# Five sampling points moved from gathers to dense sums, and the dense chunks regrouped over a tile's sixteen steps

**Profiler page.** How to read it: one execution, slowest core, us unless ns; L and a number is a source line. 1 busy time by engine, 2 the same in 40 slices (tenths; PEclk the granted TensorE clock), 3 DMA queues, 4 the chain that set the end, 5 groups by cost and what they waited for, 6 DMA issues and landing times.

```text
span 3507.6 us, 50507 instructions
## 1 busy us (share of the span) xinstructions
PE 2375.8 (68%) x14856; PEld 2115.1 (60%) x14856; DVE 1849.4 (53%) x4230; ACT 987.1 (28%) x3062; POOL 1718.8 (49%) x1805
## 2 busy tenths in 40 slices
PE   1466766677666777766676777766677666677857
PEld 1365666666665666666665666666666656666746
DVE  3444555555555555554555555555555555554525
ACT  1122222322322232232222332222222222223433
POOL 5555555445454544545455454545445454554004
PEclk6678778788877777887778788777778777877858
DMA  8411111111111111111111111111111111111120
GB/s 165 148 42 45 49 45 48 39 45 49 46 48 41 45 41 45 50 46 47 42 47 41 44 49 46 47 42 47 36 40 44 41 43 41 44 38 38 44 76 24
DMA packets 224927, 175.14 MB, mean 50 GB/s; under 512 B 151061, under 2 KB 188522, under 8 KB 224860
## 3 DMA queue, kind: packets, MB, share of 16 engines
q0 software_dynamic: 58112, 119.47, 11.7%
q1 hardware_dynamic: 166748, 54.84, 6.7%
HBM read 144.72 MB, written 30.18 MB: 50 GB/s over the span
## 4 chain that ended last, share of the span: by engine, by line
another core or an unknown queue 37%; PE 22%; issue 17%; DVE 16%; ACT 5%; DVEq 1%; ACTq 1%; DMA 0%; POOL 0%; POOLq 0%; SPq 0%
PE Y L1700 4%; PE DGB L1588 4%; DVE made L1052 4%; PE DGB L1639 3%; PE Z L1687 2%; DVE got L1142 2%; ACT hid L1464 2%; PE N L1816 2%; DVE acc L1226 1%; PE Y L1749 1%; DVE mv_p L1066 1%; PE CV L1562 1%; ACT L1449 1%; PE N L1798 1%
## 5 line engine op out<-in xcount | busy, mean ns | idle before, releaser
L870 POOL DMA_INDIRECT got<-patches,rank x1728 | 1643.8, 951 | 1482.0 <-PE DGB L1639 825.4
L1052 DVE TENSOR_TENSOR made<-TW,tent 128x1152 f32<-128x1152 f32 x512 | 692.7, 1354 | 721.3 <-remote 595.7
L1588 PE MATMUL DGB<-ident,made 128*128 128x128 f32 x4608 | 779.6, 320 | 222.2 <-issue 135.4
L1588 PEld LDWEIGHTS DGB<-ident,made 128*128 128x128 f32 x4608 | 664.6, 170 | 267.0 <-issue 212.5
L1639 PE MATMUL DGB<-ident,got 128*128 128x128 f32 x1728 | 343.7, 355 | 272.7 <-DVE got L1142 165.0
L1639 PEld LDWEIGHTS DGB<-ident,got 128*128 128x128 f32 x1728 | 281.1, 187 | 315.2 <-issue 272.9
L1464 ACT ACTIVATE hid<-Z,b 128x128 f32<-128x128 f32 x1024 | 290.2, 380 | 498.8 <-remote 426.3
L1700 PE MATMUL Y<-w,hid 128*128 128x128 f32 x2048 | 332.2, 308 | 121.3 <-ACT hid L1464 72.0
L1687 PE MATMUL Z<-xt_m,w 128*128 128x128 f32 x2048 | 328.8, 299 | 98.7 <-issue 95.8
L1700 PEld LDWEIGHTS Y<-w,hid 128*128 128x128 f32 x2048 | 298.8, 218 | 149.0 <-issue 120.1
L1394 ACT ACTIVATE spread<-DGB 128x256 f32<-128x256 f32 x256 | 98.9, 386 | 954.9 <-remote 570.4
(11 more groups left out here) (278 smaller groups left out, 2731.5 us busy)
## 6 DMA issues: line engine op xcount, KB each, us to landing
got<-patches,rank POOLq DMA_INDIRECT x1728
vwin<-vpad SPq DMA_DIRECT2D x320, 40.0 KB
patches<-arena SPq DMA_DIRECT2D x92, 96.0 KB
sorted_rows<-KT SPq DMA_DIRECT2D x8, 645.0 KB
w<-in_L_ffn_w SPq DMA_DIRECT2D x2, 2048.0 KB
patches<-w SPq DMA_DIRECT2D x24, 128.0 KB, 3.7
vpad<-vt SPq DMA_DIRECT2D x128, 16.0 KB
out<-rec SPq DMA_DIRECT2D x32, 64.0 KB
```

Of the source, the lines that this page charges most:

```text
L870: pool.indirect_dma_start(out=got[:, q, j * PATCH:(j + 1) * PATCH], out_offset=None, in_=patches[0:(q + 1) * PATCHES, :] if first else tab ...
L1052: v.tensor_tensor(made[:, n % MADE, :].rearrange("p (k y x) -> p k y x", k=K, y=CHUNK), weighed.rearrange("p (k y) -> p k y", k=K)[:, :, c ...
L1588: ins = pe.matmul(DGB[:, n % 2 * P:(n % 2 + 1) * P], made[:, n % MADE, k * P:(k + 1) * P], ident[:, :], is_transpose=True, start=(k == 0), ...
```

**Old kernel.**

- time before, median of 3 runs: 3497.48 us (3494.67 to 3501.89)
- the profiled execution: 3509.43 us
- its span: 3507.6 us
- TensorE matmuls, weight loads: 2375.8 us (68%), 2115.1 us (60%)
- VectorE, ScalarE, GpSimd: 1849.4 us (53%), 987.1 us (28%), 1718.8 us (49%)

**Task.**

```python
samp = gather(y0, x0) * (wy0 * wx0)[..., None] + gather(y0, x0 + 1) * (wy0 * wx1)[..., None] \
     + gather(y0 + 1, x0) * (wy1 * wx0)[..., None] + gather(y0 + 1, x0 + 1) * (wy1 * wx1)[..., None]
return jnp.einsum('bhwgkc,bhwgk->bhwgc', samp, weights)
...
out = out.reshape(b_, h_, w_, G * C)
return out @ out_w + out_b
```

**Modification.** Five of the sixth group's nine points leave the gathers and become a third dense group of five points, again in 8 chunks. A tile so has 49 gathered points and 24 chunks. The two full groups' 16 chunks are done two a step in steps 0 to 7, the small group's 8 chunks one a step in steps 8 to 15. `made` gets a third buffer, and the value tables one more group of channels. The diff, cut to its core:

```diff
-QJ = K
+KD = 5
+POINTS_OF = [K] * (NQ - 1) + [K - KD]
+DENSE_OF = [K, K, KD]
+DENSE_AT = [KD, KD + K, 0]
+BLOCK_OF = [1, 2, 0]
...
-DC = (G - DG) * C
+CHUNKED = len(DENSE_OF) * CHUNKS
+DC = (G - DG + 1) * C
...
-MADE = 2
+MADE = 3
...
+                def chunks(s):
+                    a, b = (2 * s, 2 * s + 2) if final or s < 8 else (s + 8, s + 9)
+                    return range(min(a, CHUNKED), min(b, CHUNKED))
...
                 def flow(s):
-                    if s == 2:
+                    if s == 0:
+                        dense("apart", i, 1)
...
+                    if s == 4 and len(DENSE_OF) > 2:
+                        dense("apart", i, 2)
...
                     if s == 15 and not final:
                         dense("weigh", i + 1, 0)
                         places("blend", i + 1)
...
-                    elif s < 15 and not (final and s > 10):
-                        dense("make", i, s + 1)
...
+                        dense("make", i + 1, 0)
+                        dense("make", i + 1, 1)
+                    elif s < 15:
+                        for n in chunks(s + 1):
+                            make(n)
                     if s in at:
                         conv("mix", i, at.index(s))
+                    mine = list(chunks(s))
                     if s - 1 in at:
...
+                    for k, n in enumerate(mine):
+                        dense("sum", i, n, None if k else freed_by(s))
+                        if n % 2:
+                            dense("copy", i, n // 2)
...
-                    for j in range(QJ):
-                        at = q * QJ + j
+                    for j in range(POINTS_OF[q]):
+                        at = q * K + j
...
-                    for k in range(K):
+                    points = DENSE_OF[n // CHUNKS]
+                    for k in range(points):
                         ins = pe.matmul(DGB[:, n % 2 * P:(n % 2 + 1) * P], made[:, n % MADE, k * P:(k + 1) * P],
```

More of the change, by code:

```diff
@@ L182, in build @@
         rank = sb("rank", [P, SRING, GJ], U32)
-        spot = sb("spot", [P, SRING, 3, 2 * K])
+        spot = sb("spot", [P, SRING, 3, sum(DENSE_OF)])
         mv_p = sb("mv_p", [P, NT, 2])
         rs_p = sb("rs_p", [P, NT])
-        got = sb("got", [P, NQ, QJ * PATCH])
-        tent = [sb(f"tent{g}", [P, 2, K, W]) for g in range(2)]
+        got = sb("got", [P, NQ, K * PATCH])
+        tent = [sb(f"tent{g}", [P, 2, n, W]) for g, n in enumerate(DENSE_OF)]
         made = sb("made", [P, MADE, K * P])
-        spread = sb("spread", [P, 2 * CHUNKS, P])
+        spread = sb("spread", [P, CHUNKED, P])
         v_dense = sb("v_dense", [P, NT, DC])
@@ L302, in build @@
         tokens_out = sem("tokens_out")
-        got_q = [Landed(sem(f"got_{q}"), QJ, ahead=0) for q in range(NQ)]
+        got_q = [Landed(sem(f"got_{q}"), POINTS_OF[q], ahead=0) for q in range(NQ)]
         setup = sem("setup")
@@ L314, in build @@
         place_t = Steps(sem("place_t"), "xT offs")
[L315 to L320, removed]
+        tent_v = [Steps(sem(f"tent{g}_v"), "apart weigh") for g in range(len(DENSE_OF))]
+        tent_s = [Steps(sem(f"tent{g}_s"), "abs tent") for g in range(len(DENSE_OF))]
+        dense_v = Steps(sem("dense_v"), " ".join(f"m{n}" for n in range(CHUNKED)))
+        dense_t = Steps(sem("dense_t"), " ".join(f"k{n}" for n in range(CHUNKED)))
+        dense_s = Steps(sem("dense_s"), "s0 s1 now " + " ".join(f"s{n}" for n in range(2, CHUNKED // 2)))
+        look_t = Steps(sem("look_t"), " ".join("ABC"[:len(DENSE_OF)]))
         look_s = Steps(sem("look_s"), "out")
@@ L366, in slot, with freed_by, make @@
                 at = MIXED if not final else (1, 4, 6, 9, 11, 13)
+                def chunks(s):
+                    a, b = (2 * s, 2 * s + 2) if final or s < 8 else (s + 8, s + 9)
+                    return range(min(a, CHUNKED), min(b, CHUNKED))
+                def freed_by(s):
+                    return (conv_s.done(f"c{NQ - 1}", i - 1) if s == 0 else
+                            conv_s.done(f"c{at.index(s - 2)}", i) if s - 2 in at else None)
+                def make(n):
+                    if n in (CHUNKS, 2 * CHUNKS):
+                        dense("weigh", i, n // CHUNKS)
+                    dense("make", i, n)
                 def flow(s):
-                    mixed = (conv_s.done(f"c{NQ - 1}", i - 1) if s == 0 else
-                             conv_s.done(f"c{at.index(s - 2)}", i) if s - 2 in at else None)
+                    if s == 0:
+                        dense("apart", i, 1)
                     if s == 2:
-                        dense("apart", i, 1)
-                    if s == 3:
                         dense("now", i, None, i + TB - 1 if val else last)
-                    if s == 7:
-                        dense("weigh", i, 1)
+                    if s == 4 and len(DENSE_OF) > 2:
+                        dense("apart", i, 2)
                     if s == 10 and not final:
@@ L381, in flow @@
                         places("blend", i + 1)
-                    if final and 7 <= s <= 10:
-                        dense("make", i, 2 * s - 6)
-                        dense("make", i, 2 * s - 5)
-                    elif s < 15 and not (final and s > 10):
-                        dense("make", i, s + 1)
-                    elif not final:
                         dense("make", i + 1, 0)
+                        dense("make", i + 1, 1)
+                    elif s < 15:
+                        for n in chunks(s + 1):
+                            make(n)
                     if s in at:
                         conv("mix", i, at.index(s))
+                    mine = list(chunks(s))
                     if s - 1 in at:
[L392 to L400, removed]
+                        conv("gather", i, at.index(s - 1), mine[0] if mine else CHUNKED)
+                    for k, n in enumerate(mine):
+                        dense("sum", i, n, None if k else freed_by(s))
+                        if n % 2:
+                            dense("copy", i, n // 2)
                     if s - 1 in at:
-                        conv("copy", i, at.index(s - 1), (s if s < 8 else min(15, 2 * s - 7)) if final else s)
+                        conv("copy", i, at.index(s - 1), mine[-1] if mine else CHUNKED - 1)
                 def first_half(e):
@@ L512, in beside @@
                         dense("look", i, 0, i - 3 if att else -1)
+                        dense("look", i, 1, i - 3 if att else -1)
                         if final:
-                            dense("look", i, 1, i - 3)
+                            dense("look", i, 2, i - 3)
                     if e == 7:
@@ L556, in beside @@
                         else:
-                            dense("look", i, 1, i - 3 if att else -1)
+                            dense("look", i, 2, i - 3 if att else -1)
                         if place:
@@ L727, in _ @@
                   for q in range(CORNERS)],
-                (ow_d[0:DC, :], out_w[DG * C:G * C, :]), (ow_d[DC:DC + 1, :], out_b.unsqueeze(0)),
+                (ow_d[0:DC, :], out_w[G * C - DC:G * C, :]), (ow_d[DC:DC + 1, :], out_b.unsqueeze(0)),
                 (rows[:, :], bproj.unsqueeze(0)),
@@ L923, in values @@
                     v.tensor_tensor(v_dense[:, bass.ds(t, 1), :].rearrange("p o f -> p (o f)"),
-                                    CV[:, P + DG * C:P + VW], vb[:, DG * C:VW], ALU.add).then_inc(*s("dense"))
+                                    CV[:, P + VW - DC:P + VW], vb[:, VW - DC:VW], ALU.add).then_inc(*s("dense"))
             def places(part, t, before=None):
@@ L990, in places @@
                     v.wait_ge(*d("rank", t))
-                    v.tensor_scalar(sp3[:, 0:2, :], p2[:, :, GJ:GK], 1.0, None, ALU.mult).then_inc(*s("spot"))
-                    v.tensor_scalar(sp3[:, 2:3, :], osb[:, 3 * GK + GJ:4 * GK].unsqueeze(1), 1.0, None,
+                    v.tensor_scalar(sp3[:, 0:2, :], p2[:, :, GJ - KD:GK], 1.0, None, ALU.mult).then_inc(*s("spot"))
+                    v.tensor_scalar(sp3[:, 2:3, :], osb[:, 3 * GK + GJ - KD:4 * GK].unsqueeze(1), 1.0, None,
                                     ALU.mult).then_inc(*s("spotw"))
@@ L1029, in dense @@
                 if part in ("apart", "weigh"):
-                    g = n
-                    at = spot[:, bass.ds(t % SRING, 1), :, g * K:(g + 1) * K].rearrange("p o a k -> p (o a) k")
+                    g, points = n, DENSE_OF[n]
+                    first = DENSE_AT[g]
+                    at = spot[:, bass.ds(t % SRING, 1), :, first:first + points].rearrange("p o a k -> p (o a) k")
                 if part == "apart":
@@ L1035, in dense @@
                     v.tensor_tensor(tent[g][:, :, :, :],
-                                    iota[:, :].unsqueeze(1).unsqueeze(1).to_broadcast([P, 2, K, W]),
-                                    at[:, 0:2, :].unsqueeze(3).to_broadcast([P, 2, K, W]),
```

(53 more changed lines are left out.)

**Estimate beforehand.** It took TensorE and VectorE, not GpSimd's gathers, to set the pace: +6.5 us in the first stretch less 5.0 in the second, net +1.5 a tile, about +50 over 32 tiles: 3,550 us, 3,400 to 3,650 in 8 of 10.

**After the run.** Run time went up by 7.1%.

The changed kernel takes 3751.57 us (median of 9 runs, 3726.78 to 3763.06) beside 3498.39 us for the kernel before (10 runs). The ratio is 1.0708, with a 95% interval of 1.0683 to 1.0734: 253 us, or 7.1%, slower.

The account below looks back on a forecast made before the run.

Parts of the forecast that it names:

- +6.5 and -12.2: Per tile: about half the first stretch's added work on the path, +6.5 us; TensorE work leaving the second stretch, -12.2 us.
- a net of +1.5 us a tile: Whole tile: first stretch +6.5 us, second stretch 5.0 us less; over 32 tiles about +50 us.
- The gathers: GpSimd: dropping five indirect gathers a tile, 5 x 0.95 us, brings next to nothing because that engine has slack.
- What the third group adds in the second stretch: TensorE, experts' steps: 6.8 us of transposes plus 1.2 of looks less 0.8 of gather transposes come back each tile.
- The net saving there: Second stretch: TensorE, its busiest engine (51.1 of 65.9 us), does 5.0 us less a tile, all counted as saved.
- How much of the move hides in the first stretch: Routing steps: of +10.8 us on VectorE and +12.2 on TensorE, about half, 6.5 us a tile, lands on the path.
- the third buffer helps: First stretch: a third product buffer helps absorb added work in waits for a buffer, such as 4.76 and 3.81 us.
- The strongest way to the other side: First-stretch waits swallow the addition, perhaps as clock 0.71 rises; 5.0 us a tile saved, about 3,340 us; faster overall: 0.33.

**Why the prediction was wrong.**

**The cause.** A tile's time is cut here into a first stretch, from the residual addition to the spreading of the queries (most of the eight routing steps), and a second, the rest, with the experts; the times are means over 20 tiles. The kernel became 7.1% slower through two parts of the change, of about equal weight. The first is the regrouping: the 16 large chunks (nine points each) were pressed into the eight routing steps, two a step. With that regrouping alone, and no work added, the kernel took 1.0324 times the time of before: a tile's first stretch rose from 28.2 to 42.5 us, and its second fell only from 74.0 to 63.9 us. The changed kernel's first stretch is as long (41.7 us). The second is the third group (the five points that were gathered before), whose small chunks stand in the experts' steps: it makes up the rest, 3.8% (7.08 less 3.24). Its transposes, 40 a tile, put into the kernel before by themselves, cost 1.0224. Together that is 5.5 of the 7.1%; the other 1.6% belong to no single run. They fit the 0.26 us that a small chunk's transpose costs in the changed kernel and the 0.08 us that one costs in the kernel before, but which wait makes that difference was not isolated. Neither part does it alone: with all the work of the change, but its 24 chunks spread evenly over the sixteen steps, the kernel still took 1.0498.

The prediction had the third group about right and the regrouping wrong in sign. For the regrouping its terms give +6.5 and -12.2, so 5.7 us a tile saved; measured with it alone were +14.3 and -10.1, so 4.2 us a tile lost. The direction, slower, was forecast right, but from a net of +1.5 us a tile in which one term was half of what it came to.

**The gathers: right.** The prediction said that taking five of 54 gathers off GpSimd brings next to nothing. VectorE was idle for 0.0 us ahead of weighing the gathered rows, before and after, so it waited for no gather. GpSimd's idle time ahead of the gathers rose from 1482.0 to 1810.4 us. No run took the five gathers out alone.

**What the third group adds in the second stretch: right in size.** It was put at 7.2 us of TensorE work a tile that go back into that stretch (6.8 for transposes, 1.2 for looks, which are the matmuls of the copied sums with the values, less 0.8 for five gather transposes). The price of the looks was misread: the page has two records for each (1024 for the 16 looks of each of 32 tiles), so eight looks come to 2.4 us by it; TensorE was busy 1.5 us a tile longer with them. Measured, from regrouping alone to the changed kernel, was 6.5 us more in the second stretch. The net saving there was put at 5.0 us and came out at 3.6, because moving the large chunks out brought 10.1 us and not the 12.2 that they were counted at. (In the prediction's own cut, at the first product of the ninth step, which lies a few us later, the same 20 tiles show a net saving of 1.9 us.)

**How much of the move hides in the first stretch: wrong, and this step failed.** The prediction counted 10.8 us more on VectorE and 12.2 on TensorE, and put "about half", 6.5 us, on the path, since both engines had idle time there. The stretch grew by 13.5 us, more than either addition as counted; in the prediction's own cut it grew by 11.9 (35.8 to 47.7), about the whole addition. With the term at 13.5 and the rest as forecast, the sum is +8.5 us a tile, or 272 us over 32 tiles (253 measured); with 6.5 it was +1.5, or 50 us. That 272 comes so near is partly chance: the 20 tiles in the middle lengthened by 9.9 us each, the first and the last ones by less. Two things stood behind the miss:

- The idle time of two engines that hand work to each other was no room here for more handing over. In one tile of the changed kernel VectorE is busy 29.29 of 40.95 us in the first stretch (21.86 of 28.21 before), 7.4 us more, and its waits ahead of products rose by 6.1 us in the mean (4.9 to 11.0). The two add up to the 13.5: the work that VectorE got there was paid in full, and new waits on top of it.
- The prediction said that the third buffer helps. It did not suffice: with two chunks a step a product often waits for a sum that runs at the same moment (4.5 of the 11.0 us, none before), and the routing work behind it in VectorE's order waits along. With a fourth buffer these waits fell from 11.0 to 4.3 us a tile, the first stretch from 41.7 to 34.9, and the kernel's time from 3751.57 to 3647.07 us.

**The strongest way to the other side: its condition came true, its result did not.** It supposed that the granted clock in the routing steps rises with denser work. It rose from 0.71 to 0.85 in the windows of one tile, a larger share of the time at the upper of its two levels (1.2 and 2.4 GHz), and TensorE's busy time there grew only from 21.46 to 25.65 us in place of the 33.7 counted. The stretch still grew by 11 us in these windows: TensorE's busy time fills only 25.65 of its 46.85 us, so faster matmuls could not hold it down.

**What stays open.** With four buffers the first stretch is still 6.7 us longer than before (34.9 against 28.2). VectorE's added products account for that amount, but the second chain, sum, copy of ScalarE, next sum, was not tried apart: the two use one PSUM bank, and the kernel keeps TensorE from writing it while ScalarE reads. In the changed kernel 170.0 us of TensorE's idle time ahead of the sums were ended by that copy, 51.7 of it once, ahead of the first tile; in the 20 tiles it is one wait of 4.4 us a tile, and the copy alone takes 0.38 us. The Trainium skill, page "PSUM — Partial Sum Buffer", section "PSUM bank collisions raise a hardware error", gives the reason for having such a wait: two engines must not touch the same bank in the same partitions at the same time, and software is to guard it by semaphores. No run here takes the wait away, so none shows that rule.

By the trace the copy is late because TensorE's release of the sum before it is late: in one tile that sum ends at 1716.70 us of the span, copy and next product start together at 1722.54, and nothing is named that ends there. A wait of this kind stands at the same place of a tile in the kernel before, and there it is the 4.9 us of waits in its first stretch. It is not new, but it means that a part of the waits called "for a buffer" is not the time of a sum, and its cause is open. Open too is why the kernel with one transpose for each small chunk (3551.05 us) is faster than regrouping alone (3630.01 us), which has no third group at all: the costs of the two parts do not simply add up.

**What to carry to other kernels.**

Where two engines alternate over a small ring of buffers, idle time on both can be the sign of a chain and not of room: before more work is moved there, count how many hand-overs a step gets, and give the ring a buffer for each piece in flight in a step on either side (here a fourth, at two pieces a step, brought 104 us). A stretch is shortened by what is taken off its busiest engine only as far as that engine sets the pace, and a run that moves the work without adding any, beside one that adds it without moving any, tells the two costs apart. When such a run is built, look for a copy or a wait that changed its place among the engine's other work: in a first form of the regrouping alone VectorE waited 7.7 us a tile behind the copy of a look, and with that copy back in its old place the kernel took 3630.01 us in place of 3667.41.

**What the runs showed of the hardware.**

TensorE has spells in which matmuls start 0.7 or 1.4 us apart though the profile shows nothing that they wait for. In the kernel before (TensorE's timeline of two successive tiles) one lies at about the same place each time, 42 and 45 us after the tile's residual addition (at 1700.79 and 1802.50):

```profile
1743.06 0.27 PE L1588 MATMUL DGB<-ident,made 128*128 128x128 f32 x1 [0.34 <-issue]
1743.76 0.65 PE L1588 MATMUL DGB<-ident,made 128*128 128x128 f32 x4 [0.43 <-issue]
1745.19 0.27 PE L1588 MATMUL DGB<-ident,made 128*128 128x128 f32 x1 [0.78 <-issue]
...
1847.02 0.31 PE L1588 MATMUL DGB<-ident,made 128*128 128x128 f32 x1 [0.80 <-issue]
1847.72 0.27 PE L1588 MATMUL DGB<-ident,made 128*128 128x128 f32 x1 [0.39 <-issue]
1849.12 0.48 PE L1687 MATMUL Z<-xt_m,w 128*128 128x128 f32 x2 [1.13 <-issue]
```

TensorE's idle time that ended by "issue" sums up to 13.0 us a tile before and 14.1 in the changed kernel, so it does not explain the 9.9 us of difference. Some of a tile's time may hang on what such spells hold up; no run here isolates that. The Trainium skill, page "Runtime: NRT & Kernel Launch", section "Instruction fetch mechanics", says that instructions are streamed in blocks, at a cost that is mostly hidden, and that a taken branch can break the prefetch. Such a stall could make spells of this kind, but no run here shows that it does.
